# The end of attention in a chunked hybrid block: head normalisation kept feature-major

### Which function is being tuned?

```python
ret = jnp.einsum('bhst,bhtd->bhsd', scores, v)
mu = jnp.mean(ret, axis=-1, keepdims=True)
var = jnp.var(ret, axis=-1, keepdims=True)
ret = (ret - mu) * jax.lax.rsqrt(var + EPS)
ret = ret.transpose(0, 2, 1, 3).reshape(B, S, D)
y = jax.nn.silu(h @ wg) * ret @ wo
x = x + y
```

### Which lines change?

The gate is projected feature-major, with the same helper as queries and keys. The values stay feature-major: ScalarE squares them straight from bank 0, two products with the block-of-ones matrix `headmask` put the sum over each head on every one of its 16 rows in bank 1, and ScalarE makes the reciprocal root there in place as exp(-0.5 ln(var + eps)). VectorE multiplies gate and values, then by the root into bank 1, from where the split is made. Both sets of turns, the copy of the values and the root on VectorE are gone. The lists of steps of all five engines are laid out anew; the lists of ScalarE, VectorE and the transfers begin at another place of the cycle, and a few steps of preparing weights are moved. Below are the functions and the parts of the lists around the end of attention.

```diff
-NEWTON = 3
...
-              half=(2820, 2824), minus=(2824, 2826))
+              half=(2820, 2824), minus=(2824, 2826),
+              eps=(2826, 2827))
...
+    put("eps", EPS)
...
         def pe_gates(pe, c):
             pe.wait_ge(q_parted, 2 * c + 2)
-            for tt in range(TT):
-                sta = [(n1.hi[:, k, tt * P:(tt + 1) * P], n1.lo[:, k, tt * P:(tt + 1) * P]) for k in range(FT)]
-                last = products(banks[1][:, tt * D:(tt + 1) * D], sta,
-                                [cut(qkvg, ALL, k, slice(3 * D, 4 * D)) for k in range(FT)], True, True)
-            last.then_inc(g_made, 1)
+            pe_features(c, 3, 1, g_made)
 
         @per_chunk
         def pe_outer(pe, c):
...
             last.then_inc(probs_used, 1)
 
         @per_chunk
-        def pe_values_turn(pe, c):
-            pe.wait_ge(ret_copied, c + 1)
+        def pe_group_var(pe, c):
+            pe.wait_ge(ret_squared, c + 1)
             for ft in range(FT):
-                for tt in range(TT):
-                    last = nc.tensor.transpose(banks[0][:, tt * D + ft * P:tt * D + (ft + 1) * P],
-                                               retT[:, ft, tt * P:(tt + 1) * P], ident)
-            last.then_inc(ret_turned, 1)
-
-        @per_chunk
-        def pe_ret_turn(pe, c):
-            pe.wait_ge(ret_gated, c + 1)
-            for ft in range(FT):
-                for tt in range(TT):
-                    o = ft * T + tt * P
-                    last = nc.tensor.transpose(banks[1][:, o:o + P], gated[:, tt, ft * P:(ft + 1) * P], ident)
-            last.then_inc(yt_turned, 1)
+                last = nc.tensor.matmul(banks[1][:, ft * T:(ft + 1) * T], const("headmask"), squares[:, ft * T:(ft + 1) * T],
+                                        start=True, stop=True)
+            last.then_inc(ret_var, 1)
 
         @per_chunk
         def pe_project(pe, c):
-            pe.wait_ge(yt_lo, c + 1)
+            pe.wait_ge(y_lo, c + 1)
             if c == 0:
                 pe.wait_ge(weight_lo, 3)
...
-        def act_values(act, c):
+        def act_group_norm(act, c):
             act.wait_ge(probs_used, 2 * (c + 1))
-            nc.scalar.activation(retT.rearrange("p f t -> p (f t)"), banks[0][:], ACT.Copy).then_inc(ret_copied, 1)
-
-        @per_chunk
-        def act_group_norm(act, c):
-            act.wait_ge(ret_turned, c + 1)
             nc.scalar.activation(squares, banks[0][:], ACT.Square).then_inc(ret_squared, 1)
 
         @per_chunk
-        def act_ret_turn(act, c):
-            act.wait_ge(yt_turned, c + 1)
-            nc.scalar.activation(n1.hi[:].rearrange("p f t -> p (f t)"), banks[1][:], ACT.Copy).then_inc(yt_hi, 1)
+        def act_group_root(act, c):
+            act.wait_ge(ret_var, c + 1)
+            nc.scalar.activation(banks[1][:], banks[1][:], ACT.Ln, bias=const("eps"), scale=1.0 / DH).then_inc(ret_log, 1)
+            act.wait_ge(ret_log, c + 1)
+            nc.scalar.activation(banks[1][:], banks[1][:], ACT.Exp, scale=-0.5).then_inc(ret_root, 1)
+
+        @per_chunk
+        def act_ret_round(act, c):
+            act.wait_ge(ret_gated, c + 1)
+            nc.scalar.activation(n1.hi[:].rearrange("p f t -> p (f t)"), banks[1][:], ACT.Copy).then_inc(y_hi, 1)
 
         @per_chunk
...
         def dve_group_gate(dve, c):
             dve.wait_ge(ret_squared, c + 1)
-            nc.vector.scalar_tensor_tensor(gated[:].rearrange("p t d -> p (t d)"), gated[:].rearrange("p t d -> p (t d)"),
-                                           0.5, banks[0][:], ALU.mult, ALU.mult).then_inc(g_scaled, 1)
-
-        @per_chunk
-        def dve_group_root(dve, c):
-            dve.wait_ge(ret_squared, c + 1)
-            done = (3 * NEWTON + 2) * c
-            nc.vector.tensor_reduce(rvar[:], squares.rearrange("p (h e) -> p h e", e=DH),
-                                    AX_X, ALU.add).then_inc(ret_var, 1)
-            dve.wait_ge(ret_var, 2 * c + 1)
-            nc.vector.tensor_scalar(rvar[:], rvar[:], 1.0 / DH, EPS, ALU.mult, ALU.add).then_inc(ret_var, 1)
-            dve.wait_ge(ret_var, 2 * c + 2)
-
-            nc.vector.tensor_scalar(rstd[:].bitcast(I32), rvar[:].bitcast(I32), 1, None,
-                                    ALU.logical_shift_right).then_inc(ret_root, 1)
-            dve.wait_ge(ret_root, done + 1)
-            nc.vector.tensor_scalar(rstd[:].bitcast(I32), rstd[:].bitcast(I32), -1.0, float(0x5F3759DF), ALU.mult,
-                                    ALU.add).then_inc(ret_root, 1)
-            for step in range(NEWTON):
-                dve.wait_ge(ret_root, done + 3 * step + 2)
-                nc.vector.tensor_tensor(rscr[:], rstd[:], rstd[:], ALU.mult).then_inc(ret_root, 1)
-                dve.wait_ge(ret_root, done + 3 * step + 3)
-                nc.vector.scalar_tensor_tensor(rscr[:], rscr[:], -0.5, rvar[:], ALU.mult,
-                                               ALU.mult).then_inc(ret_root, 1)
-                dve.wait_ge(ret_root, done + 3 * step + 4)
-                nc.vector.scalar_tensor_tensor(rstd[:], rscr[:], 1.5, rstd[:], ALU.add,
-                                               ALU.mult).then_inc(ret_root, 1)
+            dve.wait_ge(g_gated, c + 1)
+            flat = gated[:].rearrange("p t d -> p (t d)")
+            nc.vector.scalar_tensor_tensor(flat, flat, 0.5, banks[0][:], ALU.mult, ALU.mult).then_inc(g_scaled, 1)
 
         @per_chunk
         def dve_group_scale(dve, c):
             dve.wait_ge(g_scaled, c + 1)
-            dve.wait_ge(ret_root, (3 * NEWTON + 2) * (c + 1))
-            gat = gated[:].rearrange("p t (h e) -> p (t h) e", e=DH)
-            nc.vector.tensor_tensor(gat, gat, rstd[:].unsqueeze(2).to_broadcast([P, TT * HEADS, DH]),
+            dve.wait_ge(ret_root, c + 1)
+            nc.vector.tensor_tensor(banks[1][:], gated[:].rearrange("p t d -> p (t d)"), banks[1][:],
                                     ALU.mult).then_inc(ret_gated, 1)
 
         @per_chunk
         def dve_ret_split(dve, c):
-            dve.wait_ge(yt_hi, c + 1)
+            dve.wait_ge(y_hi, c + 1)
             nc.vector.tensor_tensor(n1.lo[:].rearrange("p f t -> p (f t)"), banks[1][:],
-                                    n1.hi[:].bitcast(F32).rearrange("p f t -> p (f t)"), ALU.subtract).then_inc(yt_lo, 1)
+                                    n1.hi[:].bitcast(F32).rearrange("p f t -> p (f t)"), ALU.subtract).then_inc(y_lo, 1)
 
         @per_chunk
...
         def pe_step(pe, i, low):
-            pe_down(pe, i - 2, f2, 0)
-            pe_down(pe, i - 2, f2, 1)
-            pe_collect(pe, i - 3, 4)
-            pe_down(pe, i - 2, f2, 2)
-            pe_down(pe, i - 2, f2, 3)
             pe_down(pe, i - 2, f2, 4)
             pe_down(pe, i - 2, f2, 5)
-            pe_ret_turn(pe, i - 1)
             pe_project(pe, i - 1)
             pe_norm_turn(pe, i - 2, n4)
             pe_collect(pe, i - 3, 5)
             pe_norm_turn(pe, i - 1, n2)
+            pe_collect(pe, i - 3, 6)
             pe_state_inputs(pe, i - 2)
-            pe_collect(pe, i - 3, 6)
             pe_norm_turn(pe, i, n1)
...
             pe_values(pe, i, 1)
             pe_gate_up(pe, i - 1, f2, 5, low)
-            pe_values_turn(pe, i)
+            pe_group_var(pe, i)
+            pe_collect(pe, i - 2, 4)
+            pe_down(pe, i - 1, f2, 0)
+            pe_down(pe, i - 1, f2, 1)
+            pe_down(pe, i - 1, f2, 2)
+            pe_down(pe, i - 1, f2, 3)
 
...
         def act_step(act, i):
...
             act_gate_up(act, i - 2, f2, 3)
+            act_decay(act, i - 3, 12)
             act_gate_up(act, i - 2, f2, 4)
-            act_decay(act, i - 3, 12)
-            act_values(act, i - 1)
-            act_gate_up(act, i - 2, f2, 5)
             act_group_norm(act, i - 1)
             act_decay(act, i - 3, 13)
-            act_ret_turn(act, i - 1)
+            act_gate_up(act, i - 2, f2, 5)
+            act_group_root(act, i - 1)
             act_decay(act, i - 3, 14)
+            act_ret_round(act, i - 1)
             act_norm_apply(act, i - 2, n4)
+            act_norm_apply(act, i - 1, n2)
             act_norm_turn(act, i - 2, n4)
             act_norm_round(act, i - 2, n4)
-            act_norm_apply(act, i - 1, n2)
...
         def dve_step(dve, i):
...
             dve_gate(dve, i - 3, f2, 5)
+            dve_group_gate(dve, i - 2)
             dve_up(dve, i - 3, f2, 5)
-            dve_group_root(dve, i - 2)
-            dve_group_gate(dve, i - 2)
+            dve_scan(dve, i - 4, 13)
             dve_group_scale(dve, i - 2)
-            dve_scan(dve, i - 4, 13)
+            dve_ret_split(dve, i - 2)
             dve_ffn_end(dve, i - 3, f2)
-            dve_ret_split(dve, i - 2)
+            if i == 2:
+                dve_weights(dve, 6)
             dve_norm_stats(dve, i - 3, n4)
             dve_project(dve, i - 2)
             dve_norm_stats(dve, i - 2, n2)
+            dve_scan(dve, i - 4, 14)
             if i == 2:
                 dve_wide(dve, 0)
-            dve_scan(dve, i - 4, 14)
```

(237 more changed lines are left out.)

83 lines of the change are left out of this document (1 added, 82 removed).

### What does the profiler show before the change?

The page is one execution under the profiler, slowest core; times in us unless marked ns, Lnnn a source line. Parts: engine busy times, 40 slices in busy tenths (PEclk is TensorE's granted clock), DMA queues, the critical chain, the costliest instruction groups (busy, mean ns, idle before and its releaser), DMA issues.

```text
span 738.6 us, 12077 instructions
## 1 busy us (share of the span) xinstructions
PE 603.6 (82%) x4416; PEld 540.2 (73%) x4416; DVE 549.7 (74%) x1169; ACT 351.1 (48%) x723; POOL 407.5 (55%) x358
## 2 busy tenths in 40 slices
PE   0663988899699989998799979996999788956637
PEld 0542977798588968897689869985998678845526
DVE  4565657499669996899789967997799759846633
ACT  3322312755176437653755456554755355435311
POOL 0111030388466765775668565765677468847940
PEclk9965979899899997999999969999999789976858
DMA  8500000221022122212031203210311131222100
GB/s 317 189 1 0 2 0 1 88 72 59 17 88 72 30 72 88 59 44 72 22 110 58 72 9 109 72 48 10 117 53 44 35 109 59 79 63 96 54 32 16
DMA packets 26925, 46.85 MB, mean 63 GB/s; under 512 B 2800, under 2 KB 9456, under 8 KB 26736
## 3 DMA queue, kind: packets, MB, share of 16 engines
q1 hardware_dynamic: 26864, 46.05, 19.2%
HBM read 43.68 MB, written 2.36 MB: 62 GB/s over the span
## 4 chain that ended last, share of the span: by engine, by line
PE 53%; DVE 23%; ACT 8%; issue 8%; POOL 6%; DMA 2%; SPq 1%; POOLq 0%; DVEq 0%; ACTq 0%
PE bank L304 27%; PE bank L356 10%; DVE hbuf L961 5%; PE bank L522 5%; PE bank L423 4%; PE bank L322 3%; DVE hid L782 2%; DVE n_stats L730 2%; POOL n_rstd L990 2%; PE bank L450 2%; DVE hid L788 1%; ACT gated L758 1%; DVE ret_rstd L902 1%; DMA raw_w<-w_dram 1%; ACT bank L660 1%
## 5 line engine op out<-in xcount | busy, mean ns | idle before, releaser
L961 DVE TENSOR_TENSOR_SCAN hbuf<-bank,hstate,hbuf 128x256 f32<-128x256 f32 x256 | 177.6, 736 | 34.7 <-ACT bank L660 29.1
L1017 POOL TENSOR_TENSOR hbuf<-du,b_rep 128x1024 f32<-128x1024 f32 x64 | 151.6, 2375 | 60.7 <-PE bank L522 43.6
L660 ACT ACTIVATE bank<-delta,a_neg 128x256 f32<-128x256 f32 x256 | 111.8, 470 | 98.3 <-DVE hbuf L961 98.1
L1029 POOL TENSOR_TENSOR hbuf<-hbuf,c_rep 128x1024 f32<-128x1024 f32 x64 | 152.1, 2376 | 5.2
L304 PE MATMUL bank<-in_f_hi,gu_hi 128*128 128x256 f32 x384 | 113.7, 322 | 9.6 <-DVE hid L788 4.8
L990 POOL TENSOR_TENSOR n_rstd<-n_var,cst 128x2 f32<-128x2 f32 (+1 forms) x40 | 30.5, 763 | 134.5 <-DVE n_var L735 100.1
L304 PE MATMUL bank<-in_f_lo,gu_hi 128*128 128x256 f32 x384 | 101.5, 291 | 0.0
L782 DVE SCALAR_TENSOR_TENSOR hid<-hid,bank 128x256 f32<-128x256 f32 x144 | 59.1, 411 | 54.5 <-ACT hid L580 54.0
L356 PE MATMUL bank<-dn_int,hid 128*128 128x256 f32 x384 | 95.2, 389 | 3.3 <-issue 3.3
L304 PEld LDWEIGHTS bank<-in_f_hi,gu_hi 128*128 128x128 f32 x384 | 76.3, 199 | 17.2 <-DVE hid L788 7.2
L522 PE MATMUL bank<-cst,hbuf 128*128 128x128 f32 x512 | 77.9, 303 | 13.3 <-POOL hbuf L1029 13.3
(11 more groups left out here) (161 smaller groups left out, 1325.7 us busy)
## 6 DMA issues: line engine op xcount, KB each, us to landing
c_rep<-bc_dram SPq DMA_DIRECT2D x64, 256.0 KB, 3.4
b_rep<-bc_dram SPq DMA_DIRECT2D x64, 256.0 KB, 3.8
xr<-x_dram SPq DMA_DIRECT2D x8, 256.0 KB, 5.3
out_dram<-xr SPq DMA_DIRECT2D x8, 256.0 KB, 2.2
raw_w<-w_dram SPq DMA_DIRECT2D x2, 768.0 KB, 10.1
raw_gu<-w_gu_dram SPq DMA_DIRECT2D x2, 768.0 KB, 12.0
raw_qkvg<-w_qkvg_dram SPq DMA_DIRECT2D x2, 512.0 KB, 5.9
cst<-consts_dram SPq DMA_DIRECT2D x1, 1024.0 KB, 8.3
```

The lines of the kernel that those rows point to most:

```text
L660: nc.scalar.activation(banks[6][:, ft * T:(ft + 1) * T], delta[:, c % 2, ft, :], ACT.Exp, scale=a_neg[:, k:k + 1]).then_inc(decay_made, 1)
L961: nc.vector.tensor_tensor_scan(h, banks[6][:, ft * T:(ft + 1) * T], h, hstate[:, n, ft:ft + 1], ALU.mult, ALU.add).then_inc(scanned, 1)
L1017: nc.gpsimd.tensor_tensor(hbuf[:, g % 3], du[:].unsqueeze(1).to_broadcast([P, 2, FT, T]), b_rep[:, g % RING].unsqueeze(2).to_broadcast([P, ...
L1029: nc.gpsimd.tensor_tensor(h, h, c_rep[:, g % RING].unsqueeze(2).to_broadcast([P, 2, FT, T]), ALU.mult).then_inc(outs_made, 1)
```

### How fast was the old version?

| what | before |
|---|---|
| median of 3 runs | 740.38 us (739.88 to 742.38) |
| the profiled execution's own time | 740.38 us |
| its span in the trace | 738.6 us |
| TensorE (PE) busy | 603.6 us, 82% |
| VectorE (DVE) busy | 549.7 us, 74% |
| GpSimd (POOL) busy | 407.5 us, 55% |
| ScalarE (ACT) busy | 351.1 us, 48% |
| share of the chain that ended last | PE 53%, DVE 23%, ACT 8%, issue 8%, POOL 6% |

### What happened to the run time?

The kernel now needs 4.7% less time.

The kernel takes 705.47 us (704.29 to 708.56) against 740.23 us before (the median of four runs each): a ratio of 0.953, with a 95% interval of 0.949 to 0.957, or 34.8 us less.

The account below looks back on a forecast made before the run. The prediction took TensorE to bound the steady part, with long waits at the end of attention. Savings of 1.2, 1.8 and about 1.4 us in each of 8 chunks, 35 us from 740.23, gave 705 us, range 683 to 732.

Parts of the forecast that it names:

- The sum of 4.4 us a chunk, 35 us in all: End of attention: 1.2 us of work, 1.8 us and about 1.4 us of waits saved in each of 8 chunks.
- TensorE bounds the steady part: Between 410 and 480 us TensorE is busy for 64.66 of 70 us, VectorE for 58.09, ScalarE for 38.78.
- 1.2 us of TensorE's work saved by eight turns less and two products more: End of attention, each chunk: eight turns removed, 2.3 us of TensorE, against two products of twice the width, about 1.1 us.
- The 1.8 us wait ahead of the second turns goes: End of attention: TensorE's wait ahead of the second set of turns is removed, 1.8 us a chunk.
- About 1.4 us of the 1.8 us wait ahead of the projection: TensorE's wait ahead of the output projection stays in part; about 1.4 us of it saved a chunk.
- Some 7 us from the square to the projection: Squares to projection: two products, one table load, ln, exp, scaling, rounding and split take some 7 us, beside TensorE's down products.
- VectorE loses about 5 us a chunk: VectorE has about 5 us less a chunk, which lets its scans move up but ends nothing by itself.
- Four table loads a chunk in place of two: ScalarE: ln between uses of tanh and exp makes two loads a chunk, 1.28 us each, about four; ScalarE has room.
- the rival: Loads and ln-exp hold up decays and tanh, TensorE waits there, loads add 20 us: about 755 us; slower given 0.11.

### Why was the prediction right in its time, and which of its terms were not?

**The main cause.** The time fell because the chain of dependent operations from the attention values to the split in front of the output projection became shorter: from about 11.8 to about 7.9 us in each of the last five chunks, and 95.1 us to 64.0 us over all eight, which is 31 of the 34.8 us. The new steps alone, in the old order, took the kernel from 739.8 to 713.2 us; the new order alone took it only to 736.5 us. That a shorter chain shortens the time was shown by two kernels that keep the old turns and the old order: leaving out the nine Newton operations of the root gave 718.5 us, and keeping all of them but with one operand in PSUM gave 722.9 us against 739.9. In these two the chain lost 13.8 and 10.1 us over the eight chunks and the time 21.3 and 17.0 us, so the chain is the cause, but its microseconds alone are not the whole sum; a part of the rest is the projection behind it, which took 1.7 us in place of 2.9 us in five chunks of both. VectorE's own load does not account for the times: with the new steps in the old order VectorE is busy for 60.4 us of a step and after the change for 62.9 us, yet the steps take 72.6 and 71.2 us.

**The sum of 4.4 us a chunk, 35 us in all**, met the measured 34.8 us. From the first to the last chunk's split it was 4.36 us each (520.1 us before, 489.5 after, over seven steps), 5.5 us in the last four. The whole is put together otherwise than eight equal parts: the seven steps give 30.5 us, the first split comes 3.3 us later than before, and what follows the last split is 7.6 us shorter. The terms of the sum do not all stand:

- *TensorE bounds the steady part.* It does for some 40 us of each step, not at the end of attention. Four idle products put into each of two waits added about 3.5 us of TensorE's work a chunk, and the time fell by 4 us. There the chain of small steps on the other engines sets the time, and TensorE's 92% busy says nothing about it.
- *1.2 us of TensorE's work saved by eight turns less and two products more.* This term is nothing. Each set of four turns took 0.44 us in the chain (read with eight idle products of TensorE put into each of its two waits at the end of attention, where the chain goes through both sets), and the two products take 0.86 us: a turn is one matmul, a 32-bit product of this kind is two. The prediction priced the products from the turns' durations, which overlap, and by width alone.
- *The 1.8 us wait ahead of the second turns goes.* It went with the turns.
- *About 1.4 us of the 1.8 us wait ahead of the projection.* In the last four chunks all of it went, but up to 2.4 us came back as a wait for the norm ahead of the scan: the waits for the two norms behind the projection grew from 3.5 to 5.1 us in two steps of the middle. Over all, TensorE waits 6.05 us a step before and 3.3 us after.
- *Some 7 us from the square to the projection.* It measured 7.2 us, against 9.7 us. This was luck in part: the prediction listed one table load on this way, and the trace has a second one of 1.28 us between ln and exp. The copy and the first turns ahead of the square, 1.6 us, were counted as TensorE's work and not as part of the chain; in size they make up for the term that was nothing.
- *VectorE loses about 5 us a chunk.* It lost 2.7 us a step (65.6 to 62.9 busy). Of the root's 5.4 us, 2.1 us were one operation standing still behind GpSimd's multiplication, not work. Most of the standing still moved to another place: after the change the two operations that carry the attention state on take 3.5 to 3.6 us together in most chunks, where they took 0.7 to 1.25 us before. The chain that ended last does not go through them.
- *Four table loads a chunk in place of two.* This is so: ScalarE shows a load of 1.28 us ahead of ln and another ahead of exp. ScalarE had room, and the rival, in which they and the new order hold TensorE up for 755 us, did not come about. They do lie on the way from the values to the split: the first begins 0.17 us before the two products end, so the two hold up 2.4 of its 7.9 us. The Trainium skill, "ScalarE: Activation LUTs", section "Table sets: the hidden batching unit", names a set that holds both exp and ln, so that ln and then exp need one load; the trace here shows two, and the measurement decides. A kernel with one load was not tried. By this trace it would not start the projection sooner by itself, as TensorE is at the down products of a quantised layer until then and does not wait.

**What the prediction did not see.** TensorE ran at the lower of its two clock levels behind the two waits: in the sixth chunk the projection was granted 0.50 (1.2 GHz) and took 2.94 us before, and is granted 1.00 (2.4 GHz) and takes 1.7 us after, and the mean granted clock rose from 0.893 to 0.922. This looks like a second gain, but filling the waits with idle work, which brought the clock back without touching the chain, gave only 4.0 us of the 34.8. What the clock is worth once the chain is shorter was not measured by itself. The other is GpSimd's hold on VectorE, 2.1 us in each of the last five chunks. The kernel in which it was taken away alone, with the root's scratch in PSUM, was 17.0 us faster: about half of the whole change can be had without any new mathematics.

**What stays open.** The new order is worth 3.3 us with the old steps and about 8 us with the new ones. With the new steps it shortens the same way once more, from 9.4 to about 7.9 us in each of the last five chunks, and TensorE's wait of 1.4 us ahead of the projection goes: in the old order VectorE runs two scans and an addition between the rounding and the split, so that the split begins 1.75 us after the rounding ended, and in the new order it begins 0.03 us after. This is read from the traces; no kernel moved the split alone. The gains do not add up one by one (26.5 and 3.3 us for the new steps and the new order, 34.8 us for both). In the runs with a shorter chain the granted clock is higher too, and the two were not separated.

### What carries over to other kernels?

Where several chunks overlap, look for the stretch of each step in which the busiest engine waits, and price a change there by the length of the dependent chain, not by the work that it takes from any engine. Before a chain of tiny operations is moved to another engine, look for one in it that takes ten times its usual time, and see what the neighbour engine does at that moment: here one operand in PSUM brought about half of the gain. A wait that disappears uncovers the next one, so count only what is left above it. Here the way from the values to the split now ends no later than TensorE's own work beside it, so a still shorter one would not by itself start the projection sooner.

### What did the runs show of the hardware that was not expected?

- A VectorE operation with two operands in SBUF, 0.19 us long, took 2.31 us when it began just after a GpSimd multiplication in SBUF, and ended with it; an operation of 0.69 us took 2.80 us in the same way. With one operand in PSUM none of the Newton operations took over 0.20 us, with GpSimd busy as before. The Trainium skill, "SBUF — State Buffer", section "Who interferes with whom", says that a VectorE instruction with two SBUF inputs contends with a GpSimd instruction that reads SBUF, and that the later one blocks until the other is done. The traces agree.
- Not only operations with two operands in SBUF stood still. With the old end of attention in the new order, an operation on one tensor in SBUF and two constants, 0.18 us long in the kernel before, took 1.51 us and ended 0.04 us after GpSimd's multiplication. The reduction just ahead of it, also with one SBUF operand and begun during the same multiplication, took its usual 0.68 us.
- Reading and writing these small operands in PSUM cost VectorE next to nothing: 0.20 us against 0.19 us.
- Four 128x128 turns and two 128x256 products in 32 bits are four matmuls each, and took 0.44 and 0.86 us in the chain.
